# Two experts per matmul in the slot stage, and two groups of copies moved ahead on ScalarE

## The chip, the cores and the metric

One core of one Trainium2 chip runs the whole kernel in one launch. The core's engines work side by side and meet only through semaphores: TensorE (PE, with its weight loads shown apart as PEld), VectorE (DVE), ScalarE (ACT), GpSimd (POOL), and SyncE (SP), which issues the DMAs. The metric is device time in microseconds (us), the median of several runs.

## What is computed

A transformer block on `x` of shape 4 x 2048 x 256, in float32: an attention part with 16 heads, and then a feed-forward part, each wrapped as `x + layernorm(part(layernorm(x)))`. The change lies in the feed-forward part, a mixture of 16 experts with 16 slots each:

```python
xn = _layernorm(x, ln_gamma, ln_beta)
x_unit = _l2norm(xn, axis=-1)
mu_unit = _l2norm(mu, axis=0)
logits = jnp.einsum('bnd,des->bnes', x_unit * scale, mu_unit)
dispatch = jax.nn.softmax(logits, axis=1)
combine = jax.nn.softmax(logits.reshape(B, N, E * S), axis=-1).reshape(B, N, E, S)
slot_in = jnp.einsum('bnd,bnes->besd', xn, dispatch)
h = jax.nn.gelu(jnp.einsum('besd,edh->besh', slot_in, w1) + b1[None, :, None, :], approximate=False)
slot_out = jnp.einsum('besh,ehd->besd', h, w2) + b2[None, :, None, :]
out = jnp.einsum('besd,bnes->bnd', slot_out, combine)
```

B is 4 images, N is 2048 rows, d is 256, E and S are 16 (256 slots in all), and the hidden width is 64.

## The kernel before

There are three blocks, one after the other: `block_project` (q, k, v and rotation), `block_attend` (the attention, by far the longest) and `block_experts` (the projection after attention, the layernorms and the experts). Only `block_experts` changes. It walks over the 4 images b; each image is 16 tiles (NT) of 128 rows, in 4 groups m of U = 4 tiles. Each engine has its own program, written out by hand in a fixed order, and every step waits on semaphores that count up.

For image b the work runs so:

- Rows turned and logits. TensorE turns the normalized rows XN (`turn_xn`), ScalarE copies them from PSUM to `yT` (`copy_xn`, L1940), TensorE multiplies them with `mu` (`logits`, the matmuls of `product`, L2021 into `c_mm`), VectorE scales the result into L (L1756) with the row lengths `hn`, and takes its row maximum (L1760). ScalarE then does `last_normalize` of the image before (L1963), the exponential EC (L1947) and the copy of turned EC (L1950), in one loop over m that also holds `copy_xn` of group m + 2.
- Dispatch. VectorE takes the maximum over the rows (L1764), D = L minus it (L1775), ScalarE takes the exponential, and TensorE sums `si = D^T XN` over 16 tiles (L2117). Beside this the next image's projection after attention (`front`) is fed between those matmuls.
- Slots. VectorE scales SI (L1784), TensorE turns it (L2127), VectorE copies it as SIT (L1789); TensorE multiplies the first layer expert by expert (16 experts x 2 halves of d, L2133), VectorE adds the bias (`hidden`, L1794), ScalarE does the Gelu into HG of 64 partitions x 256 slots (L2001). The second layer then has `w2` as weights (64 rows x 128 columns) and 16 columns of HG as moving side, for 16 experts x 2 halves of the output (L2139). VectorE copies its result SOT (`slot_outputs`, L1800), TensorE turns it back (4 transposes, L2146), and VectorE adds `b2` into SO (`slot_outputs_turned`, L1804). Between these steps VectorE does `residual(b + 1, 0..3)` of the next image (L1700, L1703), one before `hidden`, one after it, one before and one after `slot_outputs_turned`, and then `second_norm(b + 1)` (L1715 to L1723).
- Combine. TensorE multiplies ECT with SO tile by tile into four PSUM banks in turn (L2153, the matmuls of L2021 into `c_si` and `c_et`); VectorE takes the reciprocal of the sum (L1810), scales into D (L1813) and takes statistics (L1817), four tiles at a time, with `times_gamma` (L1728) and `row_stats` (L1733) of the next image between. Then come `last_norm` (VectorE), `last_deviation` (ScalarE, a square root, L1955), `normal`, `lengths(b + 1)` (VectorE), and in it `length_root` (ScalarE, a square root, L1930, then a table load, L1931).

Each float32 matmul that the source writes shows in the trace as two LDWEIGHTS and two MATMUL rows.

The order on ScalarE at the end of image b is `rows(b + 1)` (L1925), `last_deviation(b)`, `length_root(b + 1)`, and then, at the top of the loop for b + 1, `copy_xn(b + 1, 0)`, `copy_xn(b + 1, 1)`:

```python
                        rows(b + 1)
                    last_deviation(b)
                    if more:
                        length_root(b + 1)
```

On TensorE, after image b's last combine product, come `turn_xn(b + 1, 0)`, `logits(b + 1, 0)`, `turn_xn(b + 1, 1)`, and then for each m `logits(m + 1)`, `turn_ec(m)`, `turn_xn(m + 2)`. The second group's `turn_xn` and `logits` reuse the four half banks of the first, so they wait for the copies of the first group and for VectorE's scaling.

Of the kernel before, what the change touches and what calls it, by code (L numbers as in the profile page):

```python
# [21 lines left out]
ALU = mybir.AluOpType  # L22
# [4 lines left out]
P = 128  # L27
# [1470 lines left out]
def block_experts(nc, k, d):  # L1498
# [3 lines left out]
    with ctx:  # L1502
# [6 lines left out]
        def sem(name):  # L1509
# [12 lines left out]
        w1 = sb("w1", [P, 2, E, HID])  # L1522
        b1T = sb("b1T", [HID, E])
        w2 = sb("w2", [HID, E, C])
        b2r = sb("b2r", [P, 2, C])
# [20 lines left out]
        SIT = sb("SIT", [P, 2, SLOTS])  # L1546
        HT = sb("HT", [HID, SLOTS])
        HG = sb("HG", [HID, SLOTS])
        SOT = sb("SOT", [P, 2, SLOTS])
        SO = sb("SO", [P, 2, PAD])  # L1550
# [10 lines left out]
        (w_first, w_rows, w_experts, filled, prep, mu_psum, mu_root) = map(  # L1561
            sem, ["w_first", "w_rows", "w_experts", "filled", "prep", "mu_psum", "mu_root"])
        y_loaded = [sem(f"y_loaded{m}") for m in range(NT // U)]
        x_loaded = [sem(f"x_loaded{i}") for i in range(2)]
# [8 lines left out]
            sem, ["cmax_ready", "cmaxT_psum", "cmaxT_ready", "cmb_psum", "d_sub", "d_ready", "si_psum", "si_step"])  # L1573
        (sit_psum, sit_ready, h_psum, h_ready, hg_ready, sot_psum, sot_ready, so_psum, so_ready) = map(
            sem, ["sit_psum", "sit_ready", "h_psum", "h_ready", "hg_ready", "sot_psum", "sot_ready", "so_psum",
                  "so_ready"])
        (fo_psum, fo_step, fo_ready, bso_done, varo_ready, stdo_ready, rstdo_ready, n2_ready, out_ready) = map(
# [8 lines left out]
        with nc.Block() as block:  # L1586
            @block.sync
            def _(sp):
# [26 lines left out]
                for dst, src in [(w1[:, 0, :, :], d["w1"][:, 0:P, :].rearrange("e p h -> p e h")),  # L1615
                                 (w1[:, 1, :, :], d["w1"][:, P:C, :].rearrange("e p h -> p e h")),
                                 (b1T[:, :], d["b1T"]),
                                 (w2[:, :, :], d["w2"].rearrange("e h c -> h e c"))]:
                    sp.dma_start(dst, src).then_inc(w_experts, 16)
# [17 lines left out]
            @block.gpsimd  # L1637
            def _(pool):
                g = nc.gpsimd
                g.memset(ones[:, :], 1.0).then_inc(filled, 1)  # L1640
                g.memset(XN[:, :, C:CW], 1.0).then_inc(filled, 1)
                g.memset(SO[:, :, C:CW], 1.0).then_inc(filled, 1)
                pool.wait_ge(w_rows, 16 * 4)

                def add_beta(b, n):
                    pool.wait_ge(xn_b, b * NT + n + 1)
                    g.tensor_tensor(XN[:, n, 0:C], XN[:, n, 0:C], beta[:, :], ALU.add).then_inc(xn_ready, 1)  # L1647

                def add_out(b, n):
                    pool.wait_ge(n2_ready, b * NT + n + 1)  # L1650
                    x = X[:, b % 2, n, :]
                    g.tensor_tensor(x, x, NO[:, n % U, :], ALU.add).then_inc(out_ready, 1)  # L1652

                for n in range(NT):
                    add_beta(0, n)
                for b in range(B):
                    if b + 1 < B:
                        for n in range(NT):
                            add_beta(b + 1, n)
                    for n in range(NT):  # L1660
                        add_out(b, n)

            @block.vector
            def _(dve):
                v = nc.vector
                dve.wait_ge(filled, 3)

# [123 lines left out]
                def hidden(b):  # L1791
                    dve.wait_ge(w_experts, 16 * (4 + E))
                    dve.wait_ge(h_psum, b + 1)
                    v.tensor_tensor(HT[:, :].rearrange("h (e s) -> h e s", s=S),  # L1794
                                    et_bank[1][0:HID, 0:SLOTS].rearrange("h (e s) -> h e s", s=S),
                                    b1T[:, :].unsqueeze(2).to_broadcast([HID, E, S]), ALU.add).then_inc(h_ready, 1)

                def slot_outputs(b):
                    dve.wait_ge(sot_psum, b + 1)
                    v.tensor_copy(SOT[:, :, :].rearrange("p k s -> p (k s)"), et_bank[0][:, :]).then_inc(sot_ready, 1)  # L1800

                def slot_outputs_turned(b):
                    dve.wait_ge(so_psum, b + 1)
                    v.tensor_tensor(SO[:, :, 0:C], et_bank[1][:, :].rearrange("p (c d) -> p c d", c=2), b2r[:, :, :],  # L1804
                                    ALU.add).then_inc(so_ready, 1)
# [43 lines left out]
                for b in range(B):  # L1849
# [20 lines left out]
                    if more:  # L1870
                        residual(b + 1, 2)
                    slot_outputs_turned(b)
                    if more:
                        residual(b + 1, 3)
# [15 lines left out]
            def _(act):  # L1890
# [86 lines left out]
                for b in range(B):  # L1977
                    more = b + 1 < B
                    copy_xn(b, 0)
                    copy_xn(b, 1)  # L1980
                    for m in range(NM):
# [18 lines left out]
                    act.wait_ge(h_ready, b + 1)  # L2000
                    a.activation(HG[:, :], HT[:, :], ACT.Gelu).then_inc(hg_ready, 1)  # L2001
                    if more:
# [3 lines left out]
                        second_root(b + 1)  # L2006
                        rows(b + 1)
                    last_deviation(b)
                    if more:
                        length_root(b + 1)  # L2010
                for m in range(NM):
# [3 lines left out]
            def _(pe):  # L2015
# [73 lines left out]
                for b in range(B):  # L2089
# [39 lines left out]
                    ins.then_inc(sit_psum, 1)  # L2129
                    pe.wait_ge(w_experts, 16 * (4 + E))  # L2130
                    pe.wait_ge(sit_ready, b + 1)
                    for e in range(E):
                        ins = product(et_bank[1][0:HID, e * S:(e + 1) * S], lambda c: w1[:, c, e, :],  # L2133
                                      lambda c: SIT[:, c, e * S:(e + 1) * S])
                    ins.then_inc(h_psum, 1)
                    pe.wait_ge(hg_ready, b + 1)
                    for e in range(E):
                        for kk in range(2):
                            ins = t.matmul(et_bank[0][:, kk * SLOTS + e * S:kk * SLOTS + (e + 1) * S],  # L2139
                                           w2[:, e, kk * P:(kk + 1) * P], HG[:, e * S:(e + 1) * S], start=True,  # L2140
                                           stop=True)
                    ins.then_inc(sot_psum, 1)
                    pe.wait_ge(sot_ready, b + 1)
                    for c in range(2):
                        for kk in range(2):
                            ins = t.transpose(et_bank[1][:, (c * 2 + kk) * P:(c * 2 + kk + 1) * P],  # L2146
                                              SOT[:, kk, c * P:(c + 1) * P], k["ident"][:, :])
                    ins.then_inc(so_psum, 1)
# [59 lines left out]
```

## Time and profile before

| | |
|---|---|
| runs | 3569.93, 3573.96, 3581.12 us; median 3573.96 us |
| profiled execution | 3583.43 us, its span 3581.6 us |
| busy share of the span | PE 77%, PEld 33%, DVE 69%, ACT 79%, POOL 57% |
| mean granted TensorE clock | 0.858 of full speed |

The span is the time from the first to the last instruction in one execution that the hardware profiler recorded. A busy share is an average over three blocks with different limits, so it doesn't say what a step of one block is worth; for that one reads the order of time within the block. The granted clock of TensorE has two levels, 1.0 (2.4 GHz) and 0.5 (1.2 GHz), and the window rows show a mean of the two.

### The profile page before, as it was taken

The numbers are of one execution on the slowest core, as the hardware profiler recorded it, in microseconds if no ns is written. First come the engines' busy times: TensorE is split into PE (matmuls) and PEld (weight loads), VectorE is DVE, ScalarE is ACT, GpSimd is POOL, SyncE is SP. The second block draws the span as 40 slices with busy tenths as digits, with TensorE's granted clock in tenths as the row PEclk, the third lists the DMA queues.
The fourth block names the chain that finished last, engine by engine and source line by source line (L and its number), as shares of the span: only waits on it lengthen the run. The fifth ranks groups of instructions, "written<-read, shape, count | busy, mean of one in ns | idle before, by whom it ended". The sixth has DMA issues, their size and how long they took to land. (4 is left out here: it accounts for less than half of the span.)

```text
span 3581.6 us, 43770 instructions
## 1 busy us (share of the span) xinstructions
PE 2740.7 (77%) x15484; PEld 1190.2 (33%) x15484; DVE 2478.4 (69%) x4407; ACT 2818.6 (79%) x3164; POOL 2031.7 (57%) x1434
## 2 busy tenths in 40 slices
PE   6777688888867788876788788778888765678776
PEld 3445332222213232221222222122222212567665
DVE  6888678877735878874488777547888733565562
ACT  4566489989998989989999989999998995343441
POOL 4555356766766666666767657676676762120221
PEclk9888789899878998898899898888989977877876
DMA  3355710202005030110403002040000004001100
GB/s 89 115 138 134 174 21 2 52 10 38 13 2 85 4 49 12 29 24 2 75 13 49 12 4 49 2 75 13 19 4 4 5 2 134 24 18 53 47 24 24
DMA packets 140458, 147.01 MB, mean 41 GB/s; under 512 B 49105, under 2 KB 118353, under 8 KB 140241
## 3 DMA queue, kind: packets, MB, share of 16 engines
q1 hardware_dynamic: 140240, 144.22, 18.2%
q8 instruction: 124, 2.03, 0.3%
q14 instruction: 94, 0.76, 0.1%
HBM read 91.76 MB, written 52.43 MB: 40 GB/s over the span
## 5 line engine op out<-in xcount | busy, mean ns | idle before, releaser
L1436 DVE TENSOR_REDUCE b_mxp<-b_side 128x1 f32<-128x512 f32 (+3 forms) x1600 | 900.8, 606 | 240.9 <-PE b_side L1156 117.6
L1308 POOL TENSOR_TENSOR b_EH<-b_A 128x1024 f32<-128x1024 f32 (+3 forms) x320 | 521.1, 1639 | 820.8 <-DVE b_A L1448 820.4
L1241 ACT ACTIVATE b_E<-b_score 128x1024 f32<-128x1024 f32 x960 | 845.5, 897 | 175.3 <-PE b_score L1118 97.5
L1323 POOL TENSOR_TENSOR b_A<-b_A,b_M 128x1024 f32<-128x1024 f32 (+3 forms) x320 | 674.7, 2125 | 13.2 <-ACT b_A L1268 13.1
L1448 DVE TENSOR_SCALAR b_A<-b_side 128x512 f32<-128x512 f32 (+1 forms) x640 | 381.5, 633 | 259.8 <-PE b_side L1169 256.3
L1138 PE MATMUL b_out<-b_E,b_V 128*17 128x512 f32 (+3 forms) x3840 | 525.2, 622 | 1.2 <-ACT b_E L1241 1.2
L1409 DVE TENSOR_TENSOR b_A<-b_A,b_EH 128x1024 f32<-128x1024 f32 (+3 forms) x160 | 339.7, 2160 | 100.2 <-ACT b_EH L1249 100.1
L1156 PE MATMUL b_side<-b_KS,k_QS 102*128 102x512 bf16 (+3 forms) x800 | 288.7, 382 | 139.4 <-DVE b_mxp L1436 108.3
L1313 POOL TENSOR_TENSOR b_A<-b_A,b_EH 128x1024 f32<-128x1024 f32 (+3 forms) x160 | 388.5, 2448 | 7.0 <-ACT b_EH L1249 7.0
L1262 ACT ACTIVATE b_A<-b_A,k_eps_dis,k_root 128x1024 f32<-128x1024 f32 (+1 forms) x320 | 351.8, 1155 | 0.0
L1273 ACT ACTIVATE b_A<-b_A 128x2048 f32<-128x2048 f32 (+3 forms) x160 | 265.0, 1656 | 13.1 <-POOL b_A L1328 7.7
L1256 ACT ACTIVATE b_A<-b_A 128x2048 f32<-128x2048 f32 (+3 forms) x160 | 265.9, 1662 | 8.1 <-POOL b_A L1313 7.7
L1249 ACT ACTIVATE b_EH<-b_EH,k_m_one 128x2048 f32<-128x2048 f32 (+3 forms) x160 | 270.7, 1739 | 1.0
L1268 ACT ACTIVATE b_A<-b_A 128x2048 f32<-128x2048 f32 (+3 forms) x160 | 265.0, 1657 | 0.0
L1114 PE MATMUL b_score<-b_QS,k_KS 102*128 102x512 bf16 (+3 forms) x640 | 196.7, 380 | 76.3 <-ACT b_E L1241 76.0
L1114 PE MATMUL b_score<-k_QS,b_KS 102*128 102x512 bf16 (+3 forms) x640 | 206.6, 401 | 60.0 <-ACT b_E L1241 59.5
L1647 POOL TENSOR_TENSOR c_XN<-c_XN,c_beta 128x256 f32<-128x256 f32 x64 | 57.6, 931 | 340.2 <-DVE c_XN L1728 340.2
L1156 PEld LDWEIGHTS b_side<-b_KS,k_QS 102*128 102x128 bf16 x800 | 77.9, 100 | 396.3 <-DVE b_mxp L1436 281.9
L476 POOL TENSOR_TENSOR a_QK<-a_T 128x256 f32<-128x256 f32 x64 | 83.3, 1301 | 149.5 <-DVE a_T L552 149.5
L1118 PE MATMUL b_score<-k_identb,k_neg_lowb 128*128 128x128 bf16 x768 | 167.4, 237 | 0.0
L1138 PE MATMUL b_out<-b_A,b_V 128*17 128x512 f32 (+3 forms) x1280 | 161.7, 580 | 1.4 <-ACT b_A L1273 1.4
L1156 PE MATMUL b_side<-k_KS,k_QS 102*128 102x512 bf16 (+3 forms) x320 | 119.7, 393 | 52.2 <-DVE b_mxp L1436 39.1
(230 smaller groups left out, 4906.7 us busy)
## 6 DMA issues: line engine op xcount, KB each, us to landing
parts<-a_TS SPq DMA_DIRECT2D x32, 768.0 KB
k_QS<-parts SPq DMA_DIRECT2D x120, 128.0 KB
b_QS<-parts SPq DMA_DIRECT2D x72, 128.0 KB
v_dram<-a_V SPq DMA_DIRECT2D x16, 544.0 KB, 3.0
b_V<-v_dram SPq DMA_DIRECT2D x16, 544.0 KB, 4.7
a_X<-x SPq DMA_DIRECT2D x16, 512.0 KB, 6.6
y_dram<-b_YT SPq DMA_DIRECT2D x64, 128.0 KB, 2.0
c_Y<-y_dram SPq DMA_DIRECT2D x16, 512.0 KB, 6.8
```

Of the source, the lines that this page charges most:

```text
L1114: ins = t.matmul(score[half][:, x, c0:QT], KS[k_at[b, g]][0:KROWS, h, kb * P:(kb + 1) * P], QS[q_at[b, g]][0:KROWS, h, qt * QT + c0:(qt + ...
L1138: ins = t.matmul(obank[hyp][32 * h:32 * h + PW, c0:QT], V[:, v_at[b, g], kb, PW * h:PW * h + PW], probs[:, h, c0:QT], start=(kb == 0), sto ...
L1156: ins = t.matmul(out[:, 0:wide], QS[q_at[b, g]][0:KROWS, h, q:q + P], KS[k_at[b, g]][0:KROWS, h, c * QT:c * QT + wide], start=True, stop=n ...
L1241: a.activation(E[:, n % 2, 2 * half:2 * half + 2, c0:QT], score[half][:, :, c0:QT], ACT.Exp).then_inc(e_ready, 1)
L1249: a.activation(x, x, ACT.Sqrt, bias=k["m_one"][:, :]).then_inc(root_done, 1)
L1262: ins = a.activation(x, x, ACT.Ln, bias=k["eps_dis"][:, :], scale=k["root"][:, h:h + 1])
L1308: g_.tensor_tensor(hyp_tile(EH, n, half), x, x, ALU.mult).then_inc(sq_done, 1)
L1313: g_.tensor_tensor(x, x, hyp_tile(EH, n, 1), ALU.add).then_inc(sum_pool, 1)
L1323: ins = g_.tensor_tensor(x, x, M[:, hh, c0:QT], ALU.subtract)
L1409: v.tensor_tensor(x, x, hyp_tile(EH, n, 0), ALU.add).then_inc(sum_dve, 1)
L1436: v.tensor_reduce(mxp[:, j * G + h, c:c + 1], src[:, 0:wide], AX_X, ALU.min if g == HYP_G else ALU.max).then_inc(side_free, 1)
L1448: v.tensor_scalar(A[:, u // 2 % 2, u % 2, h, c0:QT], src[:, c0:QT], ARG_MIN, None, ALU.max).then_inc(side_free, 1)
```

## The change

Two things are changed, both in `block_experts`.

The experts are worked in pairs i = 0..7. In the first layer the weights of two experts stand side by side (128 columns) and the moving side is the 32 slots of both, so that the product has 128 rows (two experts' hidden units) by 32 columns, of which only the two diagonal blocks are wanted. The bias is laid out to fit (`b1p`, made once). The Gelu writes only the diagonal blocks, in two instructions, into HG of 128 partitions x 8 pairs x 32, whose other blocks GpSimd fills with zeros once. In the second layer HG (128 rows x 32 columns) is the weights and `w2` (128 rows, both experts, by 256) the moving side; the output lands with the slots on the partitions, 32 at a time, in the layout of SO. So the copy SOT, its four transposes and one semaphore exchange are gone, and `slot_outputs` is now the addition of `b2`, done ahead of `residual(b + 1, 2)`. `w2` and `b1T` are loaded in two halves of the partitions each.

On ScalarE `copy_xn(b + 1, 0)` is moved ahead of `last_deviation(b)`, and `copy_xn(b + 1, 1)` ahead of `length_root(b + 1)`.

```diff
-        b1T = sb("b1T", [HID, E])
-        w2 = sb("w2", [HID, E, C])
+        b1T = sb("b1T", [P, E])
+        b1p = sb("b1p", [P, E // 2])
+        w2 = sb("w2", [P, E // 2, C])
...
-        HT = sb("HT", [HID, SLOTS])
-        HG = sb("HG", [HID, SLOTS])
-        SOT = sb("SOT", [P, 2, SLOTS])
+        HT = sb("HT", [P, E // 2, 2 * S])
+        HG = sb("HG", [P, E // 2, 2 * S])
...
-                                 (b1T[:, :], d["b1T"]),
-                                 (w2[:, :, :], d["w2"].rearrange("e h c -> h e c"))]:
+                                 (b1T[0:HID, :], d["b1T"]),
+                                 (b1T[HID:P, :], d["b1T"]),
+                                 (w2[0:HID, :, :], d["w2"].rearrange("(i r) h c -> r h i c", r=2)[0]),
+                                 (w2[HID:P, :, :], d["w2"].rearrange("(i r) h c -> r h i c", r=2)[1])]:
...
+                g.memset(HG[:, :, :], 0.0).then_inc(filled, 1)
...
-                dve.wait_ge(filled, 3)
+                dve.wait_ge(filled, 4)
...
                 def hidden(b):
-                    dve.wait_ge(w_experts, 16 * (4 + E))
+                    if b == 0:
+                        dve.wait_ge(w_experts, 16 * (6 + E))
+                        pairs = b1T[:, :].rearrange("h (i r) -> h r i", r=2)
+                        for x in range(2):
+                            half = slice(x * HID, (x + 1) * HID)
+                            v.tensor_copy(b1p[half, :], pairs[half, x, :]).then_inc(b1_made, 1)
+                        dve.wait_ge(b1_made, 2)
                     dve.wait_ge(h_psum, b + 1)
-                    v.tensor_tensor(HT[:, :].rearrange("h (e s) -> h e s", s=S),
-                                    et_bank[1][0:HID, 0:SLOTS].rearrange("h (e s) -> h e s", s=S),
-                                    b1T[:, :].unsqueeze(2).to_broadcast([HID, E, S]), ALU.add).then_inc(h_ready, 1)
+                    v.tensor_tensor(HT[:, :, :], et_bank[1][:, 0:SLOTS].rearrange("h (i s) -> h i s", s=2 * S),
+                                    b1p[:, :].unsqueeze(2).to_broadcast([P, E // 2, 2 * S]),
+                                    ALU.add).then_inc(h_ready, 1)
 
                 def slot_outputs(b):
-                    dve.wait_ge(sot_psum, b + 1)
-                    v.tensor_copy(SOT[:, :, :].rearrange("p k s -> p (k s)"), et_bank[0][:, :]).then_inc(sot_ready, 1)
-
-                def slot_outputs_turned(b):
                     dve.wait_ge(so_psum, b + 1)
-                    v.tensor_tensor(SO[:, :, 0:C], et_bank[1][:, :].rearrange("p (c d) -> p c d", c=2), b2r[:, :, :],
+                    v.tensor_tensor(SO[:, :, 0:C], et_bank[0][:, :].rearrange("p (c d) -> p c d", c=2), b2r[:, :, :],
                                     ALU.add).then_inc(so_ready, 1)
...
                     slot_outputs(b)
                     if more:
                         residual(b + 1, 2)
-                    slot_outputs_turned(b)
-                    if more:
                         residual(b + 1, 3)
                         second_norm(b + 1)
...
-                    copy_xn(b, 0)
-                    copy_xn(b, 1)
+                    if b == 0:
+                        copy_xn(b, 0)
+                        copy_xn(b, 1)
...
-                    a.activation(HG[:, :], HT[:, :], ACT.Gelu).then_inc(hg_ready, 1)
+                    for r in range(2):
+                        block_of = slice(r * HID, (r + 1) * HID), slice(None), slice(r * S, (r + 1) * S)
+                        a.activation(HG[block_of], HT[block_of], ACT.Gelu).then_inc(hg_ready, 1)
...
                         rows(b + 1)
+                        copy_xn(b + 1, 0)
                     last_deviation(b)
                     if more:
+                        copy_xn(b + 1, 1)
                         length_root(b + 1)
...
-                    for e in range(E):
-                        ins = product(et_bank[1][0:HID, e * S:(e + 1) * S], lambda c: w1[:, c, e, :],
-                                      lambda c: SIT[:, c, e * S:(e + 1) * S])
+                    for i in range(E // 2):
+                        ins = product(et_bank[1][:, 2 * S * i:2 * S * (i + 1)],
+                                      lambda c: w1[:, c, 2 * i:2 * i + 2, :].rearrange("p e h -> p (e h)"),
+                                      lambda c: SIT[:, c, 2 * S * i:2 * S * (i + 1)])
                     ins.then_inc(h_psum, 1)
-                    pe.wait_ge(hg_ready, b + 1)
-                    for e in range(E):
-                        for kk in range(2):
-                            ins = t.matmul(et_bank[0][:, kk * SLOTS + e * S:kk * SLOTS + (e + 1) * S],
-                                           w2[:, e, kk * P:(kk + 1) * P], HG[:, e * S:(e + 1) * S], start=True,
-                                           stop=True)
-                    ins.then_inc(sot_psum, 1)
-                    pe.wait_ge(sot_ready, b + 1)
-                    for c in range(2):
-                        for kk in range(2):
-                            ins = t.transpose(et_bank[1][:, (c * 2 + kk) * P:(c * 2 + kk + 1) * P],
-                                              SOT[:, kk, c * P:(c + 1) * P], k["ident"][:, :])
+                    pe.wait_ge(hg_ready, (b + 1) * 2)
+                    for i in range(E // 2):
+                        rows = slice(2 * S * (i % 4), 2 * S * (i % 4 + 1))
+                        ins = t.matmul(et_bank[0][rows, i // 4 * C:(i // 4 + 1) * C], HG[:, i, :], w2[:, i, :],
+                                       start=True, stop=True)
                     ins.then_inc(so_psum, 1)
```

## Rows read from the trace of the kernel before

**Rows 1.** Busy time by window, `block_experts`: length, PE, PEld, DVE, ACT, POOL, clock, DMA.

```profile
2992.00:3581.60 589.60, 410.33 (x1980) 346.24 (x1980) 326.38 (x901) 225.44 (x505) 102.37 (x131) 0.77 0.16 49
```

**Rows 2.** Order of time, slots of image 2: start, length, engine, line, tiles, idle before.

```profile
3409.19 0.42 ACT L2001 ACTIVATE c_HG<-c_HT 64x256 f32<-64x256 f32 x1 [3.44 <-DVE c_HT L1794]
3409.66 13.83 PE L2139 MATMUL c_et<-c_HG,c_w 64*128 64x16 f32 x64 [1.03 <-ACT c_HG L2001]
3410.42 1.39 DVE L1703 BATCH_NORM_STATS2 c_stats<-c_X 128x6 f32<-128x256 f32 x4
3423.53 0.69 DVE L1800 COPY c_SOT<-c_et 128x512 f32<-128x512 f32 x1 [11.72 <-PE c_et L2139]
...
3427.38 1.42 DVE L1700 TENSOR_TENSOR c_X<-c_X,c_normed 128x256 f32<-128x256 f32 x4
...
3433.36 0.23 DVE L1810 RECIPROCAL c_rzo<-c_si 128x1 f32<-128x1 f32 x2
```

**Rows 3.** Attention: matmuls into four row groups of one bank, and that window's clock.

```profile
1507.67 0.63 PE L1138 MATMUL b_out<-b_E,b_V 128*17 128x128 f32 x8
...
1507.40:1508.40 1.00, 0.90 (x10) 0.15 (x8) 1.00 (x2) 1.00 (x1) 1.00 (x2) 0.50 0.00 0
```

**Rows 4.** Image 2's combine: products in order of time, and the clock of two windows.

```profile
3427.52 3.79 PE L2021 MATMUL c_si<-c_SO,c_ECT 128*128 128x257 f32 x8 [2.13 <-DVE c_SO L1804]
3434.16 2.00 PE L2021 MATMUL c_si<-c_SO,c_ECT 128*128 128x257 f32 x8 [0.68 <-DVE c_D L1813]
3438.63 2.00 PE L2021 MATMUL c_si<-c_SO,c_ECT 128*128 128x257 f32 x8 [0.74 <-DVE c_D L1813]
3444.41 2.57 PE L2021 MATMUL c_si<-c_SO,c_ECT 128*128 128x257 f32 x8 [2.05 <-DVE c_D L1813]
...
3427.50:3431.10 3.60, 3.58 (x8) 2.85 (x9) 3.35 (x13) 0.64 (x2) 0.00 (x0) 0.50 0.00 0
3434.00:3441.00 7.00, 6.11 (x27) 5.06 (x28) 7.00 (x25) 7.00 (x15) 3.57 (x4) 1.00 0.00 1
```

**Rows 5.** The chain that ended last, slots and first combine group of image 3.

```profile
3525.43 13.85 PE c_et L2139 x64
...
3540.04 1.13 PE c_et L2146 x4
...
3541.94 3.80 PE c_si L2021 x8
3545.73 2.98 PE c_et L2021 x8
```

**Rows 6.** Order of time from image 2 to image 3.

```profile
3449.67 1.04 PE L2026 MATMUL c_tp<-k_ident,c_XN 128*128 128x128 f32 x8
3457.31 0.31 ACT L1955 ACTIVATE c_st_o<-c_st_o,k_eps_ln 128x16 f32<-128x16 f32 x1 [15.97 <-DVE c_st_o L1677]
3459.95 0.22 ACT L1930 ACTIVATE c_hn<-c_hn 128x16 f32<-128x16 f32 x1 [2.33 <-DVE c_hn L1742]
3460.76 0.23 DVE L1749 TENSOR_SCALAR c_hn<-c_hn,c_scale 128x16 f32<-128x16 f32 x1
3461.47 1.20 ACT L1940 COPY c_yT<-c_tp 128x256 f32<-128x256 f32 x4
3461.90 5.82 PE L2021 MATMUL c_mm<-c_mu,c_yT 128*128 128x256 f32 x16 [11.19 <-ACT c_yT L1940]
3465.79 0.88 DVE L1756 TENSOR_SCALAR c_L<-c_mm,c_hn 128x256 f32<-128x256 f32 x2 [4.79 <-PE c_mm L2021]
3468.62 3.72 PE L2021 MATMUL c_mm<-c_mu,c_yT 128*128 128x256 f32 x16
```

**Rows 7.** Order of time: the bias load at the block's start, and image 0's first layer.

```profile
3013.22 2.39 SPq L1619 DMA_DIRECT2D c_b1T<-b1T  x1
...
3135.12 6.98 PE L2021 MATMUL c_et<-c_SIT,c_w 128*64 128x16 f32 x64 [0.88 <-DVE c_SIT L1789]
```

**Rows 8.** Busy time by window, image 2's dispatch, columns as in rows 1.

```profile
3367.30:3396.10 28.80, 28.75 (x137) 24.79 (x138) 9.22 (x26) 6.22 (x14) 0.00 (x0) 0.94 0.00 1
```

More of the change, by code:

```diff
@@ L1562, in block_experts @@
             sem, ["w_first", "w_rows", "w_experts", "filled", "prep", "mu_psum", "mu_root"])
+        b1_made = sem("b1_made")
         y_loaded = [sem(f"y_loaded{m}") for m in range(NT // U)]
@@ L1573, in block_experts @@
             sem, ["cmax_ready", "cmaxT_psum", "cmaxT_ready", "cmb_psum", "d_sub", "d_ready", "si_psum", "si_step"])
-        (sit_psum, sit_ready, h_psum, h_ready, hg_ready, sot_psum, sot_ready, so_psum, so_ready) = map(
-            sem, ["sit_psum", "sit_ready", "h_psum", "h_ready", "hg_ready", "sot_psum", "sot_ready", "so_psum",
-                  "so_ready"])
+        (sit_psum, sit_ready, h_psum, h_ready, hg_ready, so_psum, so_ready) = map(
+            sem, ["sit_psum", "sit_ready", "h_psum", "h_ready", "hg_ready", "so_psum", "so_ready"])
         (fo_psum, fo_step, fo_ready, bso_done, varo_ready, stdo_ready, rstdo_ready, n2_ready, out_ready) = map(
@@ L2129, in _ @@
                     ins.then_inc(sit_psum, 1)
-                    pe.wait_ge(w_experts, 16 * (4 + E))
+                    pe.wait_ge(w_experts, 16 * (6 + E))
                     pe.wait_ge(sit_ready, b + 1)
-                    for e in range(E):
-                        ins = product(et_bank[1][0:HID, e * S:(e + 1) * S], lambda c: w1[:, c, e, :],
-                                      lambda c: SIT[:, c, e * S:(e + 1) * S])
+                    for i in range(E // 2):
+                        ins = product(et_bank[1][:, 2 * S * i:2 * S * (i + 1)],
+                                      lambda c: w1[:, c, 2 * i:2 * i + 2, :].rearrange("p e h -> p (e h)"),
+                                      lambda c: SIT[:, c, 2 * S * i:2 * S * (i + 1)])
                     ins.then_inc(h_psum, 1)
-                    pe.wait_ge(hg_ready, b + 1)
-                    for e in range(E):
-                        for kk in range(2):
-                            ins = t.matmul(et_bank[0][:, kk * SLOTS + e * S:kk * SLOTS + (e + 1) * S],
-                                           w2[:, e, kk * P:(kk + 1) * P], HG[:, e * S:(e + 1) * S], start=True,
-                                           stop=True)
-                    ins.then_inc(sot_psum, 1)
-                    pe.wait_ge(sot_ready, b + 1)
-                    for c in range(2):
-                        for kk in range(2):
-                            ins = t.transpose(et_bank[1][:, (c * 2 + kk) * P:(c * 2 + kk + 1) * P],
-                                              SOT[:, kk, c * P:(c + 1) * P], k["ident"][:, :])
+                    pe.wait_ge(hg_ready, (b + 1) * 2)
[3 more added lines that the diff above has]
+                                       start=True, stop=True)
                     ins.then_inc(so_psum, 1)
```

## The prediction

> **What bounds the kernel now.** I first read the busy time by window, to place the change: it lies wholly in `block_experts`, 589.6 of 3581.6 us, where no engine is full (PE 410 us busy at a mean clock of 0.77, DVE 326, ACT 225) [rows 1]. So here a chain through the engines sets the time, and only the order of time tells what a step is worth. The same chain runs four times, once for each image; I read image 2 and check the last image apart, because it has no next image's work beside it.
>
> In the order of time of the slots the reader should see one long bar alone: the second layer's 64 matmuls, 13.83 us, while VectorE is done at 3411.81 and then stands idle for 11.72 us until SOT [rows 2]. After SOT VectorE works nearly without a stop until the first reciprocal of the combine at 3433.36, ten us after SOT started. So VectorE is late next, TensorE before it.
>
> At the change of image the reader should see ScalarE idle for 15.97 us ahead of `last_deviation`, although the turned rows lie ready in PSUM from 3450.71; the copies run at 3461.47, and VectorE then waits 4.79 us for the first logits [rows 6].
>
> **The second layer.** Now: 64 rows in 13.83 us, 0.216 each, of 128 weight columns and only 16 moving columns, so the weight load is the price. After: 8 pairs, 16 rows, of 32 weight columns and 256 moving ones. A 256-column float32 row costs what the combine's rows cost: 8 take 2.00 us and 16 take 3.72 us at the full clock [rows 4, 6], so 1.72/8 = 0.215 us each plus 0.28 of tail; at the half clock 0.43. One after another that is 16 x 0.43 + 0.3 = 7.2 us. But the outputs go in turn to four 32-row groups of one bank, as those of the attention's value products do. There 8 rows of 128 columns at the half clock, 8 x 0.215 = 1.7 us in a line, took 0.63 us: two rounds of 0.215 and 0.2 of tail [rows 3]. So four run at once. Here that makes 16/4 = 4 rounds x 0.43 + 0.2 = 1.9 us at the half clock (1.1 at the full one). The clock was 0.50 when the combine after it began [rows 4], so I take 1.9.
>
> The Trainium skill speaks against this: its page "TensorE: Matmul & The Clock Gate", section on packing small matmuls, says that LDWEIGHTS overlaps matmuls in flight only when the row group differs, and here all 128 rows are used, so the row group is always the same. By that rule the layer would be near its 7.2 us, and the time the 3533 us of the second rival below. The rows of the attention also use all 128 rows and four column groups, and speak against the rule; so I don't follow it.
>
> The first layer has as many weight columns as before: 32 rows of 128 columns, at 0.216 each 6.9 us, against 6.98 now [rows 2, 7]. I count nothing; its bounds are 0 and half of it (3.4 us) if the clock rose. The Gelu becomes two instructions of 128 columns. ScalarE took 0.42 us for 256 columns and 0.22 for 16 [rows 2, 6], so 0.31 for 128, 0.62 for both: 0.2 more, at most 0.4.
>
> **VectorE, images 0 to 2.** The Gelu ends at 3409.81, the matmuls at about 3411.8, and VectorE is free at 3411.81: its wait of 11.72 us falls to nothing, and the 0.69 of SOT goes too, less 0.1 that overlapped. The addition into SO, the residuals and `second_norm` are the same work, only in another order; the transposes were hidden behind `residual(b + 1, 2)`. That is 12.3 us for the image. VectorE is now the limit, so a full clock would give no more; the lower bound, with 7.2 us of matmuls, is 12.3 - 5.3 = 7.0.
>
> Something is given back. The combine's first 16 products now start 5.8 us ahead of VectorE's first reciprocal (3427.52, 3433.36) [rows 2, 4] and take about that time. In the new order SO is ready at 3412.5 and VectorE comes to the reciprocal at 3421.1, so the products, 6.8 us at the half clock [rows 5], end some 2 us ahead of it, and TensorE waits about 3 us for a free bank. A wait of 2.05 us was followed by products at a falling clock (2.57 us for 8, against 2.00) [rows 4]. At the half clock a group takes 6.8 us and VectorE's 0.6 ahead of it, 7.4 in all, where the round from one group to the next takes 4.47 now (3434.16 to 3438.63). So the cost lies between 0 and 2.9 us; the wait is longer than the 2.05 that showed the fall, so I take 1.8.
>
> **The copies, three changes of image.** Moved ahead, `copy_xn(b + 1, 0)` runs at about 3450.5 in ScalarE's idle time, and the first `logits` group follows on TensorE (3.7 us at the full clock, 7.2 at the half), then the next transposes (1.04). What is queued behind the waiting copies is `last_deviation` and, behind the second group, `length_root`, and VectorE waits for both. The first group ends at 3451.7, six us before VectorE has the variance at 3457.3. The second can run from 3457.6 (if the logits were slow, from 3459) and ends at 3458.8 to 3460.2; `length_root` is due at 3459.95. So the new waits cost 0 to 0.3 us. If the square roots' table did not serve copies, reloads of 1.3 us (the gap from `length_root` to the copies now) would be added, twice at most.
>
> The gain: VectorE scales its first logits at 3461.0, when `lengths` is done, instead of 3465.79. TensorE can start the second group when two tiles are scaled, at 3461.9. It has then been idle for some 6 us, so I take the price of the group that started cold, 5.82 us: it ends at 3467.7 instead of 3472.34 (3468.62 + 3.72), 4.6 us earlier. At the full clock (3.72) it would be 6.7. After that the loop of ScalarE and TensorE is as before. So 4.6, with bounds of 2.0 (two reloads) and 6.7.
>
> **The last image.** From the matmuls' start to SO: the transposes end at 3540.04 + 1.13, 15.74 us after 3525.43 [rows 5]; after: 0.2 for the Gelu and 1.9. Gain 13.6. The first combine group ran cold (3.80 + 2.98) where a full clock gives 3.9: up to 2.9 more, not counted.
>
> **What is hidden.** Two more loads at the block's start: that of the bias took 2.39 us, and its double, the halves of `w2` and the zeros for HG lie more than 100 us ahead of the first use at 3135 [rows 7]. The two bias copies of image 0 fall in VectorE's wait for its first layer. If that cover were gone they would cost about 3 us once.
>
> **The sum.** 3 x (12.3 - 1.8 + 4.6) + 13.6 = 58.9 us. Against the profiled execution's 3583.43 us that is 3524.5; I take the same amount from the median of 3573.96, for the block takes its time in both: **3515 us**.
>
> **The rivals.**
>
> *The four groups don't run side by side.* The layer takes 7.2 us. Images 0 to 2 give 7.0 instead of 12.3, the last 13.6 - 5.3, but its combine then starts warm, + 2.9. Sum 3 x (7.0 - 1.8 + 4.6) + 11.2 = 40.6: 3533 us. For it: the weights of all groups take all rows. Against: rows 3. Chance 0.11.
>
> *The copies move nothing.* TensorE only gets cold earlier, and the second logits group ends when it did. Then 3 x 10.5 + 13.6 = 45.1: 3529 us. For it: the cold group of 5.82 us sits in the middle of the gain; against: VectorE's wait of 4.79 us has no other cause. Chance 0.13.
>
> *TensorE stays at the half clock* (this ends slower). The bar that goes away kept TensorE's rows without a gap; if what is left were too broken for the clock to rise, each image's combine would lose 2.9 + 1.6 + 1.6 us (7.4 against rounds of 4.47, 5.78 and 5.78), the logits loop three rounds of about 10.7 instead of 5.8 (3.72 + 2 x 1.04), 14.7, and the dispatch 25.3 (28.75 us at a mean of 0.94) [rows 4, 6, 8]. With three dispatches, three logits loops, three combines and 9 for the last combine that is 147 us, against a gain of 64.3 without the 1.8s: 3657 us. It decides from 44% of these stretches at the half clock. Against it: the bar itself was granted the half clock throughout (its rows of 128 columns took the 0.215 of that clock), so it kept nothing warm, and the dense products after it got the full clock [rows 4]. Chance 0.03.
>
> *The change doesn't shorten the chain* (another engine is as late, or waits eat the gain down to under 11 us). I see no such engine. Chance 0.03.
>
> **How the numbers follow.** The forecast has 0.70. Its best end is 3 x (12.4 + 6.7) + 13.6 + 2.9 = 74 us, 3500 us; the two rivals at 3533 and 3529 are taken in. So 3501 to 3534, which leaves out about 0.15 with the scatter of the runs. A measurement of this kernel tells 0.3%, about 11 us, from no change: faster 0.94, same 0.03, slower 0.03.
>
> **What would show it.** Right: a second layer of 16 rows in about 2 us, VectorE's wait ahead of SO under 0.5 us in images 0 to 2, copies in two groups ahead of the square roots, first logits scaled right after `lengths`, `block_experts` about 59 us shorter. Wrong: 16 rows in 7 us; a granted clock of 0.5 in the dispatch; table loads between copies and roots; VectorE waiting over 3 us in the combine.

## The result and the profile after

| | before | changed |
|---|---|---|
| first comparison, median (lowest to highest) | 3574.97 us (3569.93 to 3581.12) | 3518.6 us (3517.07 to 3520.11), ratio 0.9842, 95% interval 0.9824 to 0.9859 |
| a later comparison | 3582.27 us (3578.62 to 3588.23) | 3518.96 us (3516.8 to 3526.05), ratio 0.9825, 0.9812 to 0.9839 |
| span of the profiled execution | 3581.6 us | 3517.8 us |
| first multiplication on mu to the last instruction | 557.6 us | 493.7 us |

The last line is the measure for the experiments, called the block's time below. It starts with VectorE's square of `mu`, some 30 us into `block_experts`, and so leaves out the two blocks ahead, which the change doesn't touch. In the ten traces of this study that square starts between 3013.6 and 3031.2 us, so what lies ahead scatters by 18 us, while the time from there on repeats to 0.1 us in the one kernel that was traced twice (493.7 and 493.6, the changed kernel). Each other kernel has one trace.

The first page line, and the busy time of `block_experts` (length, then PE, PEld, DVE, ACT, POOL, clock, DMA, as in [rows 1]), of the changed kernel:

```profile
PE 2687.2 (76%) x15148; PEld 1133.9 (32%) x15148; DVE 2474.7 (70%) x4405; ACT 2819.9 (80%) x3168; POOL 2032.7 (58%) x1435
...
2992.00:3517.80 525.80, 356.18 (x1644) 289.79 (x1644) 323.71 (x899) 226.65 (x509) 102.71 (x132) 0.80 0.18 55
```

TensorE has lost 54 us of busy time in this block (410 to 356), VectorE and ScalarE nothing worth a word: the gain is a shorter chain, not a fuller engine.

The order of time of image 2's slots, changed kernel (start, length, engine, line, tiles, idle time before and what ended it), the answer to [rows 2] and to the first two of [rows 4], and behind it the window of the second layer (columns as in [rows 1]):

```profile
3376.68 0.64 ACT L2008 ACTIVATE c_HG<-c_HT 64x128 f32<-64x128 f32 x2 [2.65 <-DVE c_HT L1804]
3377.38 1.93 PE L2149 MATMUL c_et<-c_w,c_HG 128*32 128x256 f32 x16 [1.19 <-ACT c_HG L2008]
3377.91 1.40 DVE L1707 BATCH_NORM_STATS2 c_stats<-c_X 128x6 f32<-128x256 f32 x4
3379.38 0.69 DVE L1810 TENSOR_TENSOR c_SO<-c_et,c_b2r 128x512 f32<-128x512 f32 x1
...
3380.13 3.79 PE L2030 MATMUL c_si<-c_SO,c_ECT 128*128 128x257 f32 x8 [0.82 <-DVE c_SO L1810]
...
3388.61 0.23 DVE L1816 RECIPROCAL c_rzo<-c_si 128x1 f32<-128x1 f32 x2
...
3389.41 2.00 PE L2030 MATMUL c_si<-c_SO,c_ECT 128*128 128x257 f32 x8 [3.45 <-DVE c_D L1819]
...
3377.40:3379.30 1.90, 1.90 (x16) 0.56 (x16) 1.90 (x6) 1.90 (x4) 0.00 (x0) 0.50 0.03 9
```

The bar of 13.83 us is 1.93 us, at the half clock (0.50). VectorE's statistics end at 3379.31 and its addition into SO follows at 3379.38 with no wait. TensorE now waits 3.45 us ahead of the combine's second group, and that group still runs at the full clock (2.00 us for 8).

The order of time from image 2 to image 3, changed kernel, the answer to [rows 6]:

```profile
3403.87 1.20 ACT L1944 COPY c_yT<-c_tp 128x256 f32<-128x256 f32 x4 [7.28 <-PE c_tp L2035]
3404.29 3.72 PE L2030 MATMUL c_mm<-c_mu,c_yT 128*128 128x256 f32 x16
...
3412.14 0.31 ACT L1959 ACTIVATE c_st_o<-c_st_o,k_eps_ln 128x16 f32<-128x16 f32 x1 [7.07 <-DVE c_st_o L1681]
3412.35 1.18 ACT L1944 COPY c_yT<-c_tp 128x256 f32<-128x256 f32 x4
...
3414.76 0.22 ACT L1934 ACTIVATE c_hn<-c_hn 128x16 f32<-128x16 f32 x1 [1.24 <-DVE c_hn L1746]
...
3415.58 0.23 DVE L1753 TENSOR_SCALAR c_hn<-c_hn,c_scale 128x16 f32<-128x16 f32 x1
3415.85 1.66 DVE L1760 TENSOR_SCALAR c_L<-c_mm,c_hn 128x256 f32<-128x256 f32 x4
...
3416.87 6.20 PE L2030 MATMUL c_mm<-c_mu,c_yT 128*128 128x256 f32 x16 [7.99 <-DVE c_L L1760]
...
3416.90:3423.00 6.10, 6.10 (x17) 4.89 (x18) 2.79 (x8) 3.06 (x7) 2.78 (x4) 0.59 0.26 89
```

The first copies and logits lie in what was idle time, the second copies between the two square roots, with no table load between them and 1.24 us to spare ahead of `length_root`. VectorE scales the first logits 0.27 us after it starts the last step of the lengths (5.03 before). But TensorE, after 8 us of waiting, does the second group in 6.20 us, at a mean clock of 0.59.

The chain that ended last, image 3, changed kernel, the answer to [rows 5]:

```profile
3476.15 1.98 PE c_et L2149 x16
...
3478.16 0.70 DVE c_SO L1810
...
3478.90 3.80 PE c_si L2030 x8
3482.70 2.16 PE c_et L2030 x8
```

### The profile page after: what moved, and what is told of

Read it like the earlier page. It is cut to its first block and busy times, and to the rows that moved or that the text cites. A ratio compares the mean times of both kernels' runs of the same rounds, so it can differ in the third digit from the quotient of the medians.

```text
span 3517.8 us, 43100 instructions
## 1 busy us (share of the span) xinstructions
PE 2687.2 (76%) x15148; PEld 1133.9 (32%) x15148; DVE 2474.7 (70%) x4405; ACT 2819.9 (80%) x3168; POOL 2032.7 (58%) x1435
## 5 line engine op out<-in xcount | busy, mean ns | idle before, releaser
L1323 POOL TENSOR_TENSOR b_A<-b_A,b_M 128x1024 f32<-128x1024 f32 (+3 forms) x320 | 674.7, 2126 | 13.2 <-ACT b_A L1268 13.1
```

What stands on the lines that cost most here:

```text
L1323: ins = g_.tensor_tensor(x, x, M[:, hh, c0:QT], ALU.subtract)
```

## The experiments

The times by place, in us, from the start of the first row named to the start of the second (a row for each kernel, images in order; the last column is the block's time). The third to the sixth kernel ran in a comparison of their own, where the kernel before took 3581.0 us (3572.17 to 3591.67); the last four ran in the later comparison of the first table.

| kernel | bias addition to combine's first reciprocal, images 0 to 2 | from there to the last step of the lengths | from there to the dispatch's maximum, images 1 to 3 | mu to end |
|---|---|---|---|---|
| before | 24.6, 24.6, 24.6 | 27.2, 27.3, 27.4 | 25.6, 25.4, 25.4 | 557.6 |
| changed | 12.4, 12.4, 12.4 | 28.7, 27.0, 27.0 | 21.2, 21.2, 21.2 | 493.7 |
| changed, copies in the old place | 12.4, 12.4, 12.4 | 28.6, 28.6, 28.6 | 25.9, 25.7, 25.7 | 511.1 |
| before, copies moved | 24.6, 24.6, 24.6 | 27.4, 27.1, 27.4 | 21.2, 20.0, 20.7 | 542.9 |
| changed, one row group | 16.6, 16.6, 16.6 | 29.9, 30.0, 29.8 | 20.1, 20.0, 20.1 | 512.2 |
| changed, first layer in two groups | 12.4, 13.0, 13.2 | 28.6, 28.6, 28.7 | 21.2, 21.7, 21.7 | 487.1 |
| changed, once more | 12.4, 12.4, 12.4 | 28.6, 27.1, 27.0 | 21.3, 21.1, 21.1 | 493.6 |
| changed, logits kept warm | 12.4, 12.4, 12.4 | 28.6, 28.7, 27.1 | 18.6, 18.7, 18.7 | 487.2 |
| two groups, combine kept warm | 12.4, 13.2, 12.9 | 27.6, 27.3, 27.4 | 21.7, 20.7, 20.5 | 480.6 |
| two groups, both kept warm | 12.4, 13.1, 12.4 | 27.7, 27.3, 27.3 | 18.7, 18.7, 18.7 | 473.9 |

**One part at a time.** The changed kernel with the copies put back:

```diff
                         rows(b + 1)
-                        copy_xn(b + 1, 0)
                     last_deviation(b)
                     if more:
-                        copy_xn(b + 1, 1)
                         length_root(b + 1)
...
-                    if b == 0:
-                        copy_xn(b, 0)
-                        copy_xn(b, 1)
+                    copy_xn(b, 0)
+                    copy_xn(b, 1)
```

> The changed kernel with the copies of turned rows back in their old place; the experts still work in pairs. Theory (the two parts don't touch the same wait, and add up): the copies are worth what the traces of before and after show between the last step of the lengths and the dispatch's maximum, 4.2 to 4.4 us for each of three changes of image, 12.8 us in all; so about 3531 us against 3518.6 of the changed kernel, and in the trace 25.4 us again from the last step of the lengths to the maximum, with 12.4 us from the bias addition to the first reciprocal of the combine, as in the changed kernel. Rival (the copies move nothing, the gain at that place comes from TensorE being busy at other times): within 3 us of 3519.

Measured: 3539.44 us (3528.03 to 3550.28) against 3581.0 of before on the same chip, ratio 0.9879 (0.9854 to 0.9903). The whole time scatters by 22 us and lies 8 us above the forecast, and the kernel before lies 6 us above its own of the first comparison. The block takes 511.1 us in the one trace, so the copies are worth 17.4 us there, not 12.8. The wait that they remove is back in the order of time (copies, then logits, then VectorE's first scaling):

```profile
3421.57 1.20 ACT L1944 COPY c_yT<-c_tp 128x256 f32<-128x256 f32 x4
...
3422.00 6.20 PE L2027 MATMUL c_mm<-c_mu,c_yT 128*128 128x256 f32 x16 [12.59 <-ACT c_yT L1944]
3425.89 0.88 DVE L1760 TENSOR_SCALAR c_L<-c_mm,c_hn 128x256 f32<-128x256 f32 x2 [4.79 <-PE c_mm L2027]
```

Of the 17.4, 13.9 lie between the lengths and the maximum, near the 12.8 expected, and 3.2 in the combine, which takes 28.6 us here in every image and 27.0 in two images of the changed kernel. The rival falls: the copies do move the wait. That they also change the combine of other images was in neither theory.

The kernel before with the copies moved ahead alone (the same lines as in the change, nothing else):

> The kernel before with the copies of turned rows moved ahead alone; the experts one by one. Theory (the parts add up): 12.8 us less than before, about 3562 us, 21.2 us from the last step of the lengths to the maximum, and 24.6 us from the bias addition to the first reciprocal as before. Rival (the copies help only where the slots are short): less than 4 us gained, 3571 or more.

Measured: 3571.72 us, ratio 0.9974 (0.9959 to 0.9989); the block 542.9 us, 14.7 less than before, nearly all of it between lengths and maximum (14.4). The whole time moved by 9.3 us, less than the block; the scatter of what lies ahead is large enough for that. The rival's 3571 us was counted from a kernel before of 3575 us; here that took 3581.0, and the rival's gain of less than 4 us is not what came. VectorE scales all four tiles at once and the second group of logits starts cold:

```profile
3451.39 1.66 DVE L1756 TENSOR_SCALAR c_L<-c_mm,c_hn 128x256 f32<-128x256 f32 x4
3452.41 5.74 PE L2024 MATMUL c_mm<-c_mu,c_yT 128*128 128x256 f32 x16 [6.73 <-DVE c_L L1756]
```

Pairs alone give 46.5 us of the block, copies alone 14.7, both 63.9: the parts add up but for 2.7 us.

**Are the four row groups what makes the second layer short?**

```diff
-                        rows = slice(2 * S * (i % 4), 2 * S * (i % 4 + 1))
+                        rows = slice(0, 2 * S)
```

> The changed kernel with all eight products of the second layer put on the same 32 rows of the bank (0 to 31) instead of four groups in turn; the other rows of SO then hold no result. Theory (the layer is short because four column groups run at once): 16 rows of 256 columns one after another at the half clock, about 7.2 us for the layer instead of 1.93, so VectorE waits some 5.2 us ahead of SO in each image, and the run is 15 to 21 us slower than the changed kernel, 3534 to 3540. Rival (the groups gain nothing, the rows are short for another reason): layer about 2 us again, 3519.

The 32-row groups of the output are what this text calls column groups, because the outputs' rows are the columns of the weights. Measured: 3535.67 us (3527.62 to 3542.98), ratio to before 0.9869 (0.9843 to 0.9894); the block 18.5 us longer than the changed kernel's. The layer of image 2, that window's clock, and what VectorE waits ahead of SO in all (at the end of the grouped row):

```profile
3378.66 6.16 PE L2149 MATMUL c_et<-c_w,c_HG 128*32 128x256 f32 x16 [1.19 <-ACT c_HG L2008]
...
3378.70:3384.80 6.10, 6.10 (x16) 2.43 (x16) 1.89 (x6) 2.01 (x4) 0.00 (x0) 0.58 0.01 3
...
L1810 DVE TENSOR_TENSOR c_SO<-c_et,c_b2r 128x512 f32<-128x512 f32 x4 | 2.8, 692 | 18.7 <-PE c_et L2149 18.7
```

The same 16 rows of the trace (8 products) take 6.16 us on one group and 1.93 on four; not the 7.2 of the forecast, because the clock rose towards the end (mean 0.58). VectorE waits 18.7 us in four images where it waited 3.0 in the changed kernel. So the groups run side by side, although every product uses all 128 rows of the array. The Trainium skill's rule (page "TensorE: Matmul & The Clock Gate", on packing small matmuls), that weight loads overlap matmuls in flight only where the row group differs, doesn't hold here.

**Do weight loads also run side by side?** The first layer expert by expert, neighbours on two column groups:

```diff
-                    for i in range(E // 2):
-                        ins = product(et_bank[1][:, 2 * S * i:2 * S * (i + 1)],
-                                      lambda c: w1[:, c, 2 * i:2 * i + 2, :].rearrange("p e h -> p (e h)"),
-                                      lambda c: SIT[:, c, 2 * S * i:2 * S * (i + 1)])
+                    for e in range(E):
+                        half = slice(e % 2 * HID, (e % 2 + 1) * HID)
+                        ins = product(et_bank[1][half, e * S:(e + 1) * S], lambda c: w1[:, c, e, :],
+                                      lambda c: SIT[:, c, e * S:(e + 1) * S])
```

> The changed kernel with the first layer expert by expert again (64 weight columns, 16 moving columns), but odd experts written to rows 64 to 127, so that neighbouring matmuls use two column groups; only the diagonal blocks are computed. Theory (column groups also load their weights side by side): 64 rows of 64 columns in two lines, about 3.5 us instead of 6.3 to 6.9, VectorE's wait ahead of the bias addition of 3.7 us falls under 1, some 3 us less for each image, 12 us in all: about 3507. Rival (weight loads stand in one line whatever the group): 64 x 0.109 = 7.0 us, no change, 3519 to 3521.

Measured: 3512.73 us, ratio to before 0.9811 (0.9789 to 0.9834); the block 487.1 us, 6.6 less than the changed kernel's and not 12. The first layer of image 2, the clock of that window and of its second half, VectorE's wait for the first layer in all, and the combine's second group:

```profile
3365.68 2.84 PE L2030 MATMUL c_et<-c_SIT,c_w 128*64 128x16 f32 x64 [0.88 <-DVE c_SIT L1793]
...
3365.70:3368.50 2.80, 2.80 (x64) 2.71 (x64) 2.57 (x8) 2.78 (x7) 0.00 (x0) 0.67 0.00 0
3367.00:3368.50 1.50, 1.50 (x29) 1.41 (x27) 1.28 (x4) 1.48 (x5) 0.00 (x0) 0.50 0.00 0
...
L1804 DVE TENSOR_TENSOR c_HT<-c_et,c_b1p 128x256 f32<-128x256 f32 x4 | 1.7, 424 | 3.7 <-PE c_et L2030 3.7
...
3382.51 2.66 PE L2030 MATMUL c_si<-c_SO,c_ECT 128*128 128x257 f32 x8 [3.76 <-DVE c_D L1819]
```

The same layer of the kernel before, on one group, image 2:

```profile
3401.60:3409.60 8.00, 6.98 (x64) 6.90 (x64) 3.51 (x11) 4.54 (x9) 0.00 (x0) 0.50 0.01 2
```

The 64 rows that took 6.98 us on one group take 2.84 on two. Part of that is the clock, so the two are best compared at the half clock: 0.109 us a row before (6.98/64), and about 0.052 (1.50/29) in the second half of the new layer. On one group the loads stood in one line without a gap (busy 6.90 of 6.98 us). So where two rows, each with its load of 64 weight columns, run in the time of one, weight loads run side by side too. VectorE's wait for the layer falls from 16.4 us (changed kernel, four images) to 3.7, the 12 us that were expected. Half is lost behind it: 3.2 us in the combine, which takes 28.6 us in all three images (its second group is at a falling clock, 2.66 us for 8, after a wait of 3.76), 1.4 in a wait for SO in two images, and 1.1 between lengths and maximum.

**Is the loss behind it the clock?** First the changed kernel again, as the measure of the runs behind it, on their chip:

> The changed kernel once more, on the chip of the next three, as their measure. Theory (the block of the experts takes the same time in every execution, and the scatter of the runs comes from the blocks ahead of it): 493 to 494 us from the squares of mu to the end, as in the first trace, whatever the whole time is. Rival (the block scatters too): more than 3 us away from it.

Measured: 493.6 us, place by place within 0.2 us of the first trace; the whole time is in the first table. Then 16 products of no use in each image's wait of TensorE for the lengths:

```diff
+        WARM = 16
...
                     turn_xn(b, 1)
+                    if b:
+                        pe.wait_ge(fo_ready, b * NT)
+                        for _ in range(WARM):
+                            t.matmul(si_bank[1][:, 0:C], k["ident"][:, :], mu[:, 0, :], start=True, stop=True)
```

> The changed kernel with 16 extra products of TensorE, each 128x128 by 256 columns into a free bank, after the second group of turned rows, where TensorE waits for VectorE; their result is not used. They only fill the wait of 8 us. Theory (the second group of logits takes 6.2 us instead of 3.7 because it starts at the half clock after that wait): it takes 3.7 us again, 18.7 us instead of 21.15 from the last step of the lengths to the maximum, 7 us less in all for three images; the extra products themselves cost nothing. Rival (the loop is held by ScalarE, or the extra products delay the logits): the time from lengths to maximum stays at 21 us or grows.

Measured: 3513.46 us, ratio to before 0.9805 (0.9791 to 0.9818); the block 487.2, 6.4 less than the changed kernel's. The order of time on TensorE, and the clock of the extra products and of the logits behind them:

```profile
3404.35 7.07 PE L2107 MATMUL c_si<-c_mu,k_ident 128*128 128x256 f32 x32
3412.66 3.69 PE L2031 MATMUL c_mm<-c_mu,c_yT 128*128 128x256 f32 x16 [1.23 <-DVE c_L L1761]
...
3404.30:3411.40 7.10, 7.10 (x34) 5.95 (x32) 6.43 (x25) 2.22 (x7) 3.33 (x4) 1.00 0.00 0
3412.70:3416.30 3.60, 3.60 (x18) 3.14 (x19) 2.77 (x8) 3.05 (x7) 2.79 (x4) 1.00 0.00 0
```

The second group of logits takes 3.69 us where it took 6.20, and the time to the maximum falls from 21.2 to 18.7 as forecast. This is the 6.7 that the prediction named as the copies' end at the full clock. One image's combine takes 28.7 here instead of 27.0, which eats 1.7 of the gain.

The same in the combine's wait, in the kernel with the first layer in two groups (behind the combine's product):

```diff
+        WARM_C = 8
...
+                        if more and n == U - 1:
+                            pe.wait_ge(ao_ready, (b + 2) * NT)
+                            for _ in range(WARM_C):
+                                t.matmul(mm_bank[0][:, 0:C], k["ident"][:, :], mu[:, 0, :], start=True, stop=True)
```

> The kernel with the first layer in two column groups, and 8 extra products into a free bank behind the combine's fourth tile, where TensorE waits for VectorE; their result is not used. Theory (the combine of that kernel takes 28.6 us from its first reciprocal to the lengths, and not 27.0, because the clock falls in TensorE's wait there): 27.0 us in each of three images, about 482 us from the squares of mu to the end instead of 487.05. Rival (the combine is longer for another reason, such as the extra wait ahead of SO): 28.6 again.

Measured: 3506.4 us, ratio to before 0.9784 (0.977 to 0.9797); the block 480.6, 6.5 less than without the extra products; the combine 27.3 to 27.6 us in each image, near the 27.0 expected. TensorE's order of time in the combine of image 2 (the extra products are the first row):

```profile
3375.89 3.62 PE L2162 MATMUL c_mm<-c_mu,k_ident 128*128 128x256 f32 x16
3379.97 2.00 PE L2031 MATMUL c_si<-c_SO,c_ECT 128*128 128x257 f32 x8 [0.46 <-DVE c_D L1820]
...
3390.22 2.98 PE L2031 MATMUL c_si<-c_SO,c_ECT 128*128 128x257 f32 x8 [2.04 <-DVE c_D L1820]
```

The second group is at the full clock again (2.00). The clock now falls at the last group (2.98), after the wait of 2.04 that nothing fills, and VectorE hides most of that. So most of the loss in the combine was the clock.

Both kinds of extra products, and the first layer in two groups:

> Everything together: pairs in the second layer, first layer in two column groups, copies moved ahead, and extra products in both waits of TensorE. Theory (the gains add up): 487.05 - 5 - 7 = about 475 us from the squares of mu to the end, and about 3500 us in all, under both kernels. Rival (the same clock gain is counted twice, or dense TensorE in both places moves the fall of the clock into the dispatch): 480 or more.

Measured: 3502.03 us (3498.39 to 3506.91), ratio to before 0.9776 (0.9762 to 0.9789), the fastest of all, 17 us under the changed kernel's 3518.96 on that chip; the block 473.9 us against 475 expected. The gains add up (487.1 - 6.5 - 6.4 = 474.2).

## Why the prediction was right, and where its terms were off

The forecast was 3515 us, 58.9 less than before, in 3501 to 3534; measured were 56.4 less in the first comparison and 63.3 in the later one. The block itself gave 63.9. The two whole-time differences lie on both sides of that; the 18 us by which the start of the block scatters are enough for it. From place to place, in us gained:

| place | forecast | traces |
|---|---|---|
| bias addition to combine, images 0 to 2 | 3 x 12.3 = 36.9 | 3 x 12.2 = 36.7 |
| combine to lengths | 3 x (-1.8) = -5.4 | -1.5 + 0.3 + 0.4 = -0.8 |
| lengths to the dispatch's maximum | 3 x 4.6 = 13.8 | 4.4 + 4.2 + 4.2 = 12.8 |
| maximum to D | 0 | 1.0 + 0.5 + 0 = 1.5 |
| D to the end of the dispatch sum | 0 | -1.2 - 1.1 - 0.9 = -3.2 |
| dispatch sum to bias addition | 0 | 0.8 + 0.8 + 1.0 = 2.6 |
| last image, bias addition to SO | 13.6 | 13.5 |
| last combine | 0 (up to 2.9) | 0.8 |
| sum | 58.9 | 63.9 |

**The second layer** came out at 1.93 us where 4 rounds of 0.43 and 0.2 of tail gave 1.9. The window row shows it at the half clock (0.50) as taken. The condition of its rival, one group after another, was tried in the run with one row group and cost 18.5 us of the block. (That rival, of 3533 us, is the first in the prediction's list, where the sentence on the rule calls it the second.) VectorE is the limit behind it, as the step said: it has no wait ahead of SO in images 0 to 2.

**The copies** gave 4.2 to 4.4 us for each change of image against 4.6. The reason for not taking 6.7 was right: the second group started cold (6.20 us), and the extra products, which kept it warm, brought 18.7 us where the traces had 21.2. No reload of the square roots' table showed. The rival by which they move nothing falls by the two runs of one part alone: 17.4 us of the block with the pairs in place, 14.7 without.

**The mis-sized term** is the loss of 1.8 us in each combine. The mechanism is right: the combine of image 0 shows it,

```profile
3155.55 3.67 PE L2030 MATMUL c_si<-c_SO,c_ECT 128*128 128x257 f32 x8 [2.59 <-DVE c_D L1819]
```

8 products in 3.67 us after a wait of 2.59, 1.5 us lost. But images 1 and 2, with a wait of 3.45, ran at the full clock and lost nothing; they even gained 0.3 and 0.4, because the kernel before had a falling clock at the last group there (2.57 us for 8 in image 2 [rows 4]) and the changed kernel has none. So the step that failed is "the wait is longer than the 2.05 that showed the fall, so I take 1.8": the length of the wait alone doesn't say whether the clock falls. The trace of before spoke against the step already. In its image 0 the last group came after the same wait and ran at the full clock:

```profile
3177.98 2.00 PE L2021 MATMUL c_si<-c_SO,c_ECT 128*128 128x257 f32 x8 [2.04 <-DVE c_D L1813]
```

The images of the changed kernel differ in what came before the wait. These are the windows of the combine's first 16 products, images 0 and 2:

```profile
3146.20:3153.00 6.80, 6.70 (x16) 5.05 (x16) 6.29 (x23) 3.67 (x6) 0.00 (x0) 0.55 0.00 0
3380.10:3386.00 5.90, 5.83 (x16) 4.46 (x16) 5.83 (x20) 3.36 (x5) 0.00 (x0) 0.64 0.00 0
```

In image 0 they ran at the half clock almost to their end (0.55), took 6.70 us and left a short wait, after which the clock fell. In image 2 the clock rose earlier (0.64), they took 5.83 us and left a longer wait, after which it didn't fall. An earlier rise is not the whole of it, for in the run with the first layer in two groups the fall came after a wait of 3.76. With the copies put back all three images lost time in the combine (28.6), with the logits kept warm two of three. So a change elsewhere in the image moves the fall; what decides where it comes stays open.

**The places counted at nothing** moved by some us either way (1.5 - 3.2 + 2.6 = 0.9). That they nearly cancel is luck. In the places looked at the clock moved with them. The dispatch has a lower mean clock after than before (windows of image 2, changed kernel first):

```profile
3334.40:3367.30 32.90, 31.57 (x144) 26.69 (x144) 12.10 (x40) 6.25 (x15) 0.00 (x0) 0.91 0.00 0
```

```profile
3367.30:3399.00 31.70, 30.46 (x144) 25.93 (x144) 12.01 (x38) 6.22 (x14) 0.00 (x0) 0.95 0.00 1
```

The same 144 rows take 1.1 us more of TensorE at 0.91 than at 0.95. Why the clock is lower there stays open. The first layer, which I had left at 6.9 us, took 6.0 on the mean of four images (24.1 us in all), with the clock up for part of it. That the pairs of the first layer themselves save no weight columns was right, and the run with two column groups shows what would have: 2.84 us.

TensorE at the half clock throughout, the rival that ends slower, didn't come: the block's mean clock rose from 0.77 to 0.80.

## What to carry to other kernels

When small matmuls are bound by their weight loads, first look for a form in which the large side streams and the outputs fall on different 32-row groups: the rows run side by side, and the result may already lie in the layout that the next step wants. Cost such a step by a row of the same trace that has the form, and ask which engine is late next: here VectorE, so a faster second layer would have given nothing more. In a chain with waits, treat the granted clock as part of the price: where TensorE waits several us ahead of a step that counts, a few products of no use can be worth more than they cost, as in the two waits tried here (6.4 and 6.5 us of the block).

## What the hardware showed that the prediction did not count on

Weight loads of two column groups run side by side: 64 loads of 64 columns in 2.71 us at a mean clock of 0.67, where the same loads in one line took 6.9 us at 0.50. And 16 products (32 rows) that compute nothing of use, in each of three images, made the block 6.4 us shorter: the clock stayed at 1.0 in the group behind the wait, where it had been 0.59.
